# A mixing stage without GpSimd: its products on VectorE, its sums as identity matmuls on TensorE

**Profiler page.** How to read it: one execution, slowest core, us unless ns; L and a number is a source line. 1 busy time by engine, 2 the same in 40 slices (tenths; PEclk the granted TensorE clock), 3 DMA queues, 4 the chain that set the end, 5 groups by cost and what they waited for, 6 DMA issues and landing times. The chain is left out here.

```text
span 416.5 us, 7380 instructions; the slowest of 8 cores (412.7 to 416.5 us)
## 1 busy us (share of the span) xinstructions
PE 361.3 (87%) x2966; PEld 170.3 (41%) x2966; DVE 314.3 (75%) x562; ACT 207.4 (50%) x251; POOL 74.3 (18%) x89
## 2 busy tenths in 40 slices
PE   5999999999999699997999999999997799219893
PEld 2455333333334243564553333333343233025593
DVE  3566999999951448786679999999414799997692
ACT  1352777787775134312516777777751492071311
POOL 5970000000000000382000000000003095802000
PEclk9899999999999699999999999999995999757998
DMA  7196000000010010000970000000000799900001
GB/s 187 43 241 151 2 0 3 2 1 2 3 30 0 2 39 2 0 2 6 240 161 1 2 2 2 2 2 3 1 2 0 100 125 117 112 1 0 2 5 39
DMA packets 42513, 17.02 MB, mean 41 GB/s; under 512 B 38224, under 2 KB 39600, under 8 KB 42480
## 3 DMA queue, kind: packets, MB, share of 16 engines
q1 hardware_dynamic: 41856, 15.65, 20.3%
q10 hardware_dynamic: 624, 0.91, 0.7%
HBM read 6.96 MB, written 0.68 MB: 18 GB/s over the span
## 5 line engine op out<-in xcount | busy, mean ns | idle before, releaser
L432 DVE TENSOR_REDUCE l_maxima<-l_ring 128x1 f32<-128x512 f32 x256 | 162.9, 678 | 15.2 <-PE l_ring L281 13.8
L409 ACT ACTIVATE l_probs<-l_scores 128x1024 f32<-128x1024 f32 x128 | 131.2, 1025 | 59.1 <-PE l_scores L303 59.1
L315 PE MATMUL l_pv<-l_probs,v_ext_sb 128*32 128x256 f32 x1024 | 81.8, 391 | 4.5 <-ACT l_weighed L403 3.4
L281 PE MATMUL l_ring<-k_swapped_sb,q_swapped_sb 64*128 64x512 f32 x128 | 51.3, 460 | 0.0
L281 PE MATMUL l_ring<-k_stack_sb,q_stack_sb 64*128 64x512 f32 x128 | 50.3, 457 | 0.7 <-DVE k_stack_sb L426 0.7
L303 PE MATMUL l_scores<-q_swapped_sb,k_swapped_sb 64*128 64x512 f32 x128 | 49.4, 453 | 0.0
L303 PE MATMUL l_scores<-q_stack_sb,k_stack_sb 64*128 64x512 f32 x128 | 48.2, 449 | 0.0
L506 POOL TENSOR_TENSOR l_turned<-l_turned,l_inv 128x96 f32<-128x96 f32 x16 | 5.6, 349 | 215.9 <-DVE l_inv L463 215.9
L315 PEld LDWEIGHTS l_pv<-l_probs,v_ext_sb 128*32 128x32 f32 x1024 | 20.6, 107 | 49.0 <-ACT l_probs L409 45.2
L303 PEld LDWEIGHTS l_scores<-q_swapped_sb,k_swapped_sb 64*128 64x128 f32 x128 | 19.5, 184 | 26.9 <-issue 26.0
L303 PEld LDWEIGHTS l_scores<-q_stack_sb,k_stack_sb 64*128 64x128 f32 x128 | 19.3, 184 | 27.1 <-issue 26.4
(11 more groups left out here) (243 smaller groups left out, 492.3 us busy)
## 6 DMA issues: line engine op xcount, KB each, us to landing
toeplitz_sb<-taps_rows SPq DMA_DIRECT2D x4, 1152.0 KB, 20.7
q_swapped_sb<-q_stack_sb SPq DMA_DIRECT2D x16, 256.0 KB, 5.2
k_swapped_sb<-k_stack_sb SPq DMA_DIRECT2D x16, 256.0 KB, 5.8
w_conv_sb<-conv ACTq DMA_DIRECT2D x1, 432.0 KB, 8.0
x_quads_sb<-xhat_sb SPq DMA_DIRECT2D x4, 96.0 KB
out<-x_sb SPq DMA_DIRECT2D x2, 192.0 KB, 2.2
consts_sb<-consts SPq DMA_DIRECT2D x1, 320.5 KB, 4.9
w_sb<-w SPq DMA_DIRECT2D x2, 144.0 KB, 7.3
```

Of the source, the lines that this page charges most:

```text
L281: pe.matmul(ring[r % RING][:], low_rows(0, h)[:, c * P:(c + 1) * P], low_rows(1, h)[:, half(i)], start=True, stop=True).then_inc(S["ring_f ...
L315: ins = pe.matmul(pv[32 * j:32 * j + 32, 0:QUARTER], v_ext[:, c, h, :], probs[:, u % PROBS, j * QUARTER:(j + 1) * QUARTER], start=(c == 0) ...
L409: act.activation(probs[:, u % PROBS, :], scores[u % 2][:].rearrange("p i n -> p (i n)"), ACT.Exp).then_inc(S["exp_done"], 1)
L432: ins = dve.tensor_reduce(maxima[:, h % 2, c, i:i + 1], ring[r % RING][:], AX.X, ALU.max)
```

**Starting point.**

| What | Measured |
|---|---|
| Time of the profiled execution | 418.28 us |
| Span of its slowest core | 416.5 us |
| Spans of the cores | 412.7 to 416.5 us |
| Busy in the span: PE, DVE, ACT, POOL | 361.3, 314.3, 207.4, 74.3 us |
| DVE busy from 335 to 365 us | 30.0 of 30 us |
| POOL busy from 335 to 365 us | 23.4 of 30 us |
| PE busy from 335 to 355 us, and from 360 to 370 us | 20.0 of 20 us, and 0 of 10 us |
| Granted TensorE clock, 325 to 355 us | 1.00 |
| Granted TensorE clock, 360 to 375 us | 0.50 |

**Task.**

```
def wkv_scan(w, u, k, v):
    ...
    def step(carry, kv):
        aa, bb, pp = carry
        kt, vt = kv
        ww = u + kt
        p = jnp.maximum(pp, ww)
        e1 = jnp.exp(pp - p)
        e2 = jnp.exp(ww - p)
        y = (e1 * aa + e2 * vt) / (e1 * bb + e2)
        ww2 = pp + w
        p2 = jnp.maximum(ww2, kt)
        f1 = jnp.exp(ww2 - p2)
        f2 = jnp.exp(kt - p2)
        return ((f1 * aa + f2 * vt, f1 * bb + f2, p2), y)
...
r = jax.nn.sigmoid(jnp.einsum('btc,dc->btd', x_seq, Wr))
real_w = -jnp.exp(w_param)
x_fwd = wkv_scan(real_w, u, k, v)
x_bwd = jnp.flip(wkv_scan(real_w, u, jnp.flip(k, 1), jnp.flip(v, 1)), 1)
h = r * (x_fwd + x_bwd) * 0.5
mu = jnp.mean(h, -1, keepdims=True)
var = jnp.mean((h - mu) ** 2, -1, keepdims=True)
hn = (h - mu) * jax.lax.rsqrt(var + 1e-05) * ln_g + ln_b
out_g = jnp.einsum('btc,dc->btd', hn, Wo)
...
y = jax.lax.conv_general_dilated(x, conv_w, (1, 1), 'SAME', dimension_numbers=('NCHW', 'OIHW', 'NCHW'))
y = y * (bn_g / jnp.sqrt(1.0 + 1e-05)).reshape(1, C, 1, 1) + bn_b.reshape(1, C, 1, 1)
y = jnp.where(y > 0, y, 0.01 * y)
return out_g * gamma_g + y * gamma_s
```

**Patch.** GpSimd has no program in this stage any more. `ahead`, f2·v and e2·v become products on VectorE, placed between its scans. The additions of e2 to both denominators, and of e2·v to one numerator (d = 1), become pairs of matmuls with the identity that accumulate in PSUM; the other numerator's addition (d = 0) is on VectorE. ScalarE copies one denominator back to SBUF; the other is read from PSUM. The convolution is split into its halves: the first ahead of the identity matmuls, the second behind them. The leaky output is made from one ScalarE copy per half and a VectorE instruction, and its addition to x moves to between the two halves of the channel statistics. Two small matmuls and their copies move ahead of the convolution.

```diff
-        conv, conv_neg = sb("conv", [C, N]), sb("conv_neg", [C, N])
+        conv, leaky = sb("conv", [C, N]), sb("leaky", [C, N])
...
+        ps_den, ps_num = [regions[2], regions[0]], regions[1]
...
-            pe.wait_ge(S["v_out"], 1)
-            for i in range(HALVES):
+            pe.wait_ge(D["f2_done"][1], 1)
+            pe.wait_ge(S["ln_g_in"], 1)
+            pe.matmul(ps_small[0:C, 0, 0:C], const["chan_centre"], turn_mix[:, C:], start=True, stop=True)
+            pe.matmul(ps_small[0:C, 1, 0:1], weights["o"], cols["ln_b"], start=True, stop=True).then_inc(S["small_done"], 1)
+
+            def convolve(i):
                 for t in range(9):
                     dy, dx = divmod(t, 3)
                     rows = xhat[:, i * H // 2 + dy:(i + 1) * H // 2 + dy, dx:dx + W]
                     ins = pe.matmul(ps_conv[0:C, i, :].rearrange("p (y x) -> p y x", x=W), weights["conv"][:, t, :], rows,
                                     start=(t == 0), stop=(t == 8))
-            ins.then_inc(S["conv_done"], 1)
-
-            pe.wait_ge(D["f2_done"][1], 1)
-            pe.wait_ge(S["ln_g_in"], 1)
-            pe.matmul(ps_small[0:C, 0, 0:C], const["chan_centre"], turn_mix[:, C:], start=True, stop=True)
-            pe.matmul(ps_small[0:C, 1, 0:1], weights["o"], cols["ln_b"], start=True, stop=True).then_inc(S["small_done"], 1)
-
-            pe.wait_ge(S["gate_done"], 1)
-            pe.wait_ge(D["e_link"][0], 2)
+                ins.then_inc(S["conv_done"], 1)
+
+            def added(out, term, first):
+
+                for i in range(HALVES):
+                    ins = pe.matmul(out[0:C, i, :], const["ident"][0:C, 0:C], term[:, half(i)], start=first, stop=not first,
+                                    skip_group_check=True)
+                return ins
+
+            pe.wait_ge(S["v_out"], 1)
+            convolve(0)
+
             pe.wait_ge(S["turn_mix_done"], 1)
             pe.wait_ge(S["shift_done"], 1)
+            pe.wait_ge(D["e2_done"][1], 1)
+            added(ps_den[1], e2[1], True)
+            pe.wait_ge(D["den_link"][1], 1)
+            added(ps_den[1], den[1], False).then_inc(D["den_done"][1], 1)
+
+            pe.wait_ge(D["e2_done"][0], 1)
+            added(ps_den[0], e2[0], True)
+            pe.wait_ge(D["den_link"][0], 1)
+            added(ps_den[0], den[0], False).then_inc(D["den_done"][0], 1)
+
+            pe.wait_ge(S["gate_done"], 1)
+            pe.wait_ge(D["num_link"][1], 1)
+            added(ps_num, num[1], True)
+            pe.wait_ge(D["e2v_done"][1], 1)
+            added(ps_num, e2v[1], False).then_inc(D["num_done"][1], 1)
+            convolve(1)
...
+            def take_conv(i):
+
+                act.wait_ge(S["conv_done"], i + 1)
+                act.activation(conv[:, half(i)], ps_conv[0:C, i, :], ACT.Identity, bias=cols["bn_b"],
+                               scale=cols["bn_scale"]).then_inc(S["conv_out"], 1)
...
+            act.wait_ge(S["small_done"], 1)
+            act.activation(turn_mix[:, C:], ps_small[0:C, 0, 0:C], ACT.Copy).then_inc(S["turn_mix_done"], 1)
+            act.activation(shift[:], ps_small[0:C, 1, 0:1], ACT.Copy, scale=cols["gamma_g"]).then_inc(S["shift_done"], 1)
...
-            act.wait_ge(S["conv_done"], 1)
-            act.activation(conv[:], whole(ps_conv), ACT.Relu, bias=cols["bn_b"], scale=cols["bn_scale"])
-            act.activation(conv_neg[:], whole(ps_conv), ACT.Relu, bias=cols["leak_b"],
-                           scale=cols["leak_scale"]).then_inc(S["conv_out"], 1)
+            take_conv(0)
+            act.wait_ge(D["den_done"][0], 1)
+            act.activation(den[0][:], whole(ps_den[0]), ACT.Copy).then_inc(D["den_done"][0], 1)
...
+            act.wait_ge(S["table_loaded"], 2)
+            act.activation(std[0:C, 0:1], eps[0:C], ACT.Sqrt).then_inc(S["table_loaded"], 1)
+            take_conv(1)
...
-            for d in range(DIRECTIONS):
+
+            dve.wait_ge(S["ku_out"], 1)
+            dve.tensor_tensor(ahead[:], before(peak, 1)[0:C], ku[:], ALU.subtract).then_inc(D["ahead_done"][1], 1)
+
+            def scan_bb(d):
                 dve.wait_ge(D["f1_done"][d], 1)
                 dve.wait_ge(D["f2_done"][d], 1)
                 scan(bb, d, f1[d][:], f2[d][:], 0.0, ALU.mult, ALU.add).then_inc(D["bb_done"][d], 1)
-            def summed(d):
-
+                dve.wait_ge(S["v_out"], 1)
+                dve.tensor_tensor(f2v[d][:], f2[d][:], v[:], ALU.mult).then_inc(D["f2v_done"][d], 1)
+
+            def scan_aa(d):
+                dve.wait_ge(D["f2v_done"][d], 1)
+                scan(aa, d, f1[d][:], f2v[d][:], 0.0, ALU.mult, ALU.add).then_inc(D["aa_done"][d], 1)
+
+            def weigh_bb(d):
                 dve.wait_ge(D["bb_done"][d], 1)
                 dve.wait_ge(D["e1_done"][d], 1)
                 dve.tensor_tensor(den[d][:], e1[d][:], before(bb, d), ALU.mult).then_inc(D["den_link"][d], 1)
+
+            def weigh_aa(d):
                 dve.wait_ge(D["aa_done"][d], 1)
                 dve.tensor_tensor(num[d][:], e1[d][:], before(aa, d), ALU.mult).then_inc(D["num_link"][d], 1)
                 dve.wait_ge(D["e2_done"][d], 1)
-                dve.wait_ge(D["den_link"][d], 1)
-                dve.tensor_tensor(den[d][:], den[d][:], e2[d][:], ALU.add).then_inc(D["den_done"][d], 1)
-
-            for d in range(DIRECTIONS):
-                dve.wait_ge(D["f2v_done"][d], 1)
-                scan(aa, d, f1[d][:], f2v[d][:], 0.0, ALU.mult, ALU.add).then_inc(D["aa_done"][d], 1)
-            summed(1)
-            summed(0)
+                dve.tensor_tensor(e2v[d][:], e2[d][:], v[:], ALU.mult).then_inc(D["e2v_done"][d], 1)
+
+            scan_bb(0)
+            scan_bb(1)
+            weigh_bb(1)
+            scan_aa(0)
+            weigh_bb(0)
+            scan_aa(1)
+            weigh_aa(1)
             dve.wait_ge(S["gate_done"], 1)
             dve.tensor_scalar(gate[:], gate[:], GATE_MAX, 1.0, ALU.min, ALU.add).then_inc(S["gate_kept"], 1)
-            for d in range(DIRECTIONS):
-                dve.wait_ge(D["den_done"][d], 1)
-            done(dve.tensor_tensor(common[:], den[0][:], den[1][:], ALU.mult))
+            dve.wait_ge(D["den_done"][1], 1)
             dve.wait_ge(S["gate_kept"], 1)
-            for i in range(HALVES):
-                dve.tensor_tensor(common[:, half(i)], gate[:, half(i)], common[:, half(i)], ALU.mult
+            done(dve.tensor_tensor(common[:], whole(ps_den[1]), gate[:], ALU.mult))
+            dve.wait_ge(D["den_done"][0], 2)
+            for i in range(HALVES):
+                dve.tensor_tensor(common[:, half(i)], den[0][:, half(i)], common[:, half(i)], ALU.mult
                                   ).then_inc(S["common_done"], 1)
-
-            for d in (1, 0):
-                dve.wait_ge(D["num_done"][d], 1)
-                ins = dve.scalar_tensor_tensor(out=num[d][:], in0=num[d][:], scalar=-0.5, in1=den[1 - d][:], op0=ALU.mult,
-                                               op1=ALU.mult)
-            done(ins)
+            weigh_aa(0)
+            dve.wait_ge(D["num_done"][1], 1)
+            dve.scalar_tensor_tensor(out=num[1][:], in0=whole(ps_num), scalar=-0.5, in1=den[0][:], op0=ALU.mult,
+                                     op1=ALU.mult).then_inc(D["num_link"][1], 1)
+            dve.wait_ge(D["num_link"][0], 1)
+            dve.wait_ge(D["e2v_done"][0], 1)
+            dve.tensor_tensor(num[0][:], num[0][:], e2v[0][:], ALU.add).then_inc(D["num_done"][0], 1)
+            dve.wait_ge(D["num_done"][0], 1)
+            done(dve.scalar_tensor_tensor(out=num[0][:], in0=num[0][:], scalar=-0.5, in1=whole(ps_den[1]), op0=ALU.mult,
+                                          op1=ALU.mult))
+            dve.wait_ge(D["num_link"][1], 2)
             done(dve.tensor_tensor(num[0][:], num[0][:], num[1][:], ALU.add))
...
+            dve.wait_ge(S["conv_out"], HALVES)
+            dve.scalar_tensor_tensor(out=leaky[:], in0=conv[:], scalar=LEAK, in1=conv[:], op0=ALU.mult, op1=ALU.max
+                                     ).then_inc(S["leaky_done"], 1)
...
+                if i == 0:
+                    dve.wait_ge(S["leaky_done"], 1)
+                    dve.wait_ge(S["x_shifted"], 1)
+                    dve.scalar_tensor_tensor(out=x[:], in0=leaky[:], scalar=cols["gamma_s"], in1=x[:], op0=ALU.mult, op1=ALU.add
+                                             ).then_inc(S["x_mixed"], 1)
...
-            dve.wait_ge(S["leaky_done"], 1)
-            dve.wait_ge(S["x_shifted"], 1)
-            dve.scalar_tensor_tensor(out=x[:], in0=conv[:], scalar=cols["gamma_s"], in1=x[:], op0=ALU.mult, op1=ALU.add
-                                     ).then_inc(S["x_mixed"], 1)
...
-        @block.gpsimd
-        def _(pool):
-            pool.wait_ge(S["ku_out"], 1)
-            pool.wait_ge(D["peak_done"][1], 1)
-            pool.tensor_tensor(ahead[:], before(peak, 1)[0:C], ku[:], ALU.subtract).then_inc(D["ahead_done"][1], 1)
-            for d in range(DIRECTIONS):
```

(17 more changed lines are left out.)

**Outcome.** New time over old: 0.9921, so faster.

The kernel after takes 415.02 us, the median of 7 runs, where the kernel before takes 417.86 us, the median of 7: the ratio is 0.9921, with a 95% interval of 0.9902 to 0.9940. That is 0.8% faster, 3.3 us by the ratio; 6.4 us was forecast.

The account below looks back on a forecast made before the run. VectorE's queue was taken as the bound: 32 us instead of 40, less a 3 to 4 us stall, put h 5.5 us earlier; with the leak and faster turns, net about 6.4 us, so 411.3 us, range 409.3 to 414.5.

Parts of the forecast that it names:

- Turns between VectorE and GpSimd, and the prices without them: From first state scan to h, both engines alternate by instruction; without GpSimd, scans cost 2.3 us and products 1.2 us.
- A stall of 3 to 4 us at TensorE's sums, and h 5.5 us earlier: VectorE, at 353.5 us, waits for TensorE's additions and ScalarE's copy near 357 us; h ends near 369 us.
- Turns of h (the matmuls that transpose it) in half the time, and the addition to x out of the tail: After h, TensorE at full clock halves 5.46 us of transposing matmuls; the convolution's addition to x leaves the tail.
- 1.2 lost to the leak: After h, making the leaky output costs VectorE 1.2 us more.
- Net gain about 6.4 us: Whole kernel: the gain left after all terms, for a time of 411.3 us.
- Half clock through the longer TensorE queue, the way to a slower kernel: From 341 us, half convolutions and additions take 52 us, not 26; about 438 us; chance of slower by over 0.5%: 0.04.

**Why the prediction was wrong: the cause of the gain held, the way to the end did not.**

The kernel became faster because VectorE no longer takes turns with GpSimd. With GpSimd's subtraction, products and additions moved to VectorE alone, and no identity matmul, the kernel took 411.06 us, ratio 0.9843 (0.9823 to 0.9864), and its scans 2.2 to 2.3 us each. The full change kept only half of that, ratio 0.9921, because the end of its stage waits 2.5 us longer for TensorE and the depthwise stage grew by 1.1 us, where it grew by 0.4 with the smaller change.

- **Turns between VectorE and GpSimd, and the prices without them: right.** The prediction read from stretched products that the two engines exclude each other for whole instructions, and priced a scan at 2.3 us and a product at 1.2. After the change scans take 2.28 us and products 1.19 to 1.22 us. In the kernel before, the ends of the two engines' instructions alternate: GpSimd's at 356.3 us, VectorE's product at 357.4, GpSimd's at 359.6, VectorE's next product at 360.7, so 1.1 us for a product and 2.2 us for an instruction of GpSimd. The Trainium skill, in SBUF — State Buffer, section "Who interferes with whom", says that a VectorE instruction with two inputs in SBUF contends with a GpSimd instruction that reads SBUF, and that the pair of ports is an exclusive lock. The trace agrees: a product of 1.19 us took 3.36 us and ended 1.1 us after GpSimd's instruction did.
- **A stall of 3 to 4 us at TensorE's sums, and h 5.5 us earlier: right, but two misses offset each other.** VectorE waited 3.33 us where the stall was forecast and 1.19 us more just ahead of it, 4.5 us in all; its queue without the waits took 31.0 us where 32 was forecast. h ended 5.64 us earlier. The sums on TensorE were not worth it: three additions taken from VectorE save about 3.4 us at 1.13 us from start to start, and the waits cost 4.5. Without the identity matmuls h ended 1.04 us earlier still.
- **Turns of h (the matmuls that transpose it) in half the time, and the addition to x out of the tail: right in the clock, wrong in what they are worth.** The turns ran at full clock and took 1.57 us for each half. But VectorE had waited for them only 1.7 to 2.6 us before, the leak took 1.22 us, and the addition to x, 1.25 us, still stands in VectorE's queue ahead of the end of x. From the end of h to the end of x the change brought 0.80 us (9.83 us before, 9.03 after). The forecast's own terms, 5.5 for h, 1.2 lost to the leak and 2.7 for the turns, make 7.0 and not 6.4, and more if the addition to x had counted. So that x was complete 6.44 us earlier, as forecast, is in part luck.
- **"Net gain about 6.4 us": the step that failed.** It took the end of x on VectorE for the end of the stage, and the stage's gain for the kernel's; the wait behind x has no term, so it was put at no change. The stage ends when the last engine does, and that is TensorE: in all the kernels measured here the next stage's statistics start 1.1 us after its last matmul. Its warming matmuls (results not used, there to keep its clock up) stand in two groups of ten, ahead of and behind the matmuls that turn the normalized rows back. In the kernel before, the last ten ended 0.2 us behind x (385.04 against 384.81 us). After, the first ten ran at full clock and were done 2.11 us before the normalized rows came. These wait longer for VectorE, as the order of its instructions shows: the leak (1.22 us) and the addition to x (1.25 us) now stand ahead of the second half's statistics, and those ahead of the normalization. With the arithmetic alone moved, where neither stands there, the same ten left at most 0.5 us without work. The granted clock fell to 0.50, the last ten took 3.68 us instead of 2.32, and ended 2.69 us behind x (382.09 against 379.40 us). With nine more matmuls in the first group the last ten took 2.32 us and the stage lost 1.67 us; with six fewer in the last group it lost another 1.30, and the kernel took 411.96 us, ratio 0.9871 (0.9851 to 0.9891).
- **The depthwise stage: put at no change without a reason.** TensorE's stream of matmuls in that stage has gaps 128 matmul records apart, of 0.2 to 0.9 us where the trace shows one. The 24 records of the six additions moved a third gap into the stage, which took 1.07 us longer from its first tap matmul to its last sum. With 24 tiny matmuls added to the kernel before, the gaps came at the same places, the stage took 15.98 us instead of 14.95, and the time rose by 0.27% (0.11 to 0.42%). Of the 1.07 us about 0.75 go with the third gap, by the means of four kernels with three gaps and two with two; the rest is within the scatter of the gaps' lengths.
- **Half clock through the longer TensorE queue, the way to a slower kernel: did not happen.** On the slowest core the granted clock was 1.00 from 325 to 377 us. It fell later, once in the stage, behind idle time that the change had made.

The sum over the mean core is 6.44 - 2.50 - 1.07 = 2.87 us; the medians of the times differ by 2.84 us. Both hints were there to be read in the kernel before: its warming matmuls already ended last, and its gaps already came 128 records apart.

**What to carry to other kernels.**

When a stage becomes shorter, follow every engine to the stage's end and not only the one that bounded it: filler work sized for the old timing can become the last thing that the end waits for. Work that an engine was waiting for can give back no more than that wait. An instruction that is several times longer than its like, and ends a fixed time after another engine's instruction, is probably waiting inside; price it by its undisturbed like. And try the smallest part of a change by itself: here moving products and additions to VectorE alone gave twice the gain of handing sums to TensorE as well.

**What the hardware showed that was not expected.**

In a run of 576 matmul records TensorE's stream of instructions stopped at fixed counts: every 128 matmul records, each with its weight load, so every 256 instructions, for 0.2 to 0.9 us where the trace shows a stop; on some cores the first of the places shows none. The matmuls here run straight on, so a stop shows in the stage's time, and matmuls added in an earlier stage moved the stops by as many records as were added: 24, or 9. The Trainium skill, in Runtime: NRT & Kernel Launch, section "Instruction fetch mechanics", says that engines refill their instruction memory in blocks of 256 instructions, at a cost that is mostly hidden. The spacing agrees with the trace; the cost here is visible on TensorE, and the measurement decides. That the stops are these refills is inferred from the spacing and from their moving with the count; no record of a fetch was matched to them.

After 2.11 us without work, behind warming matmuls that had run at a granted clock of 1.00, the clock was 0.50 from 378 to 381 us; with 0.17 us without work it stayed at 1.00.
